# Two of four weight tiles clipped from below on ScalarE in the quantising chunks

**Profile.** One profiled execution on the slowest core, in us unless ns is written; L12 is line 12 of the kernel. 1 busy time (PEld: TensorE's weight loads), 2 busy tenths in 40 slices (PEclk: granted clock), 3 DMA queues, 4 the chain that ended last, 5 costly groups with the idle time before them and its releaser, 6 DMA issues.

```text
span 2037.2 us, 33491 instructions; the slowest of 8 cores (2007.3 to 2037.2 us)
## 1 busy us (share of the span) xinstructions
PE 1676.6 (82%) x11058; PEld 920.1 (45%) x11058; DVE 1415.6 (69%) x2250; ACT 1030.6 (51%) x1812; POOL 259.0 (13%) x393
## 2 busy tenths in 40 slices
PE   0558878777777777763399999999999999999997
PEld 0245545455444445441145444444444444544443
DVE  3257656666788877772277777877777778777774
ACT  2266767666666666660144445445454454444542
POOL 0002222122222222230000000000000000000000
PEclk9788989898888888986699999999999999999998
DMA  7356767767666667666601101101011010110100
GB/s 235 106 188 215 245 226 229 226 222 226 212 206 208 204 209 208 208 218 157 163 5 39 42 22 42 38 25 42 22 42 42 22 42 22 42 42 22 42 21 22
DMA packets 70201, 241.90 MB, mean 119 GB/s; under 512 B 8720, under 2 KB 18064, under 8 KB 65552
## 3 DMA queue, kind: packets, MB, share of 16 engines
q1 hardware_dynamic: 47808, 160.58, 24.6%
q0 software_dynamic: 22224, 79.18, 12.3%
HBM read 200.93 MB, written 42.47 MB: 119 GB/s over the span
## 4 chain that ended last, share of the span: by engine, by line
PE 59%; DVE 12%; DMA 12%; ACT 7%; issue 7%; POOL 1%; DVEq 0%; SPq 0%; ACTq 0%; POOLq 0%
PE F L755 21%; PE F1a L738 11%; PE F1b L738 11%; PE KO L564 4%; DMA s_wst<-w2T 3%; PE QBb L579 3%; DVE s_wmk L944 2%; DMA s_E<-lts 2%; DMA s_wst<-w1T 2%; DVE s_wqo L948 2%; PE TPa L721 2%; DMA s_b1x<-b 2%; DMA pts<-s_ltp 2%; PE TPb L721 2%; PE F1a L742 1%
## 5 line engine op out<-in xcount | busy, mean ns | idle before, releaser
L755 PE MATMUL F<-s_w2r,s_qhfm 128*128 128x512 fp8e4 x2048 | 464.2, 380 | 0.5 <-ACT s_qhfm L1341 0.5
L755 PEld LDWEIGHTS F<-s_w2r,s_qhfm 128*128 128x128 bf16 x2048 | 195.5, 98 | 213.9 <-issue 3.0
L738 PE MATMUL F1a<-s_w1r,s_qxfm 128*128 128x512 fp8e4 x1024 | 245.9, 384 | 5.0 <-ACT s_qxfm L1341 5.0
L738 PE MATMUL F1b<-s_w1r,s_qxfm 128*128 128x512 fp8e4 x1024 | 241.9, 379 | 0.0
L664 PE MATMUL KO<-s_wo,s_Yfm 128*128 128x512 bf16 x512 | 135.0, 424 | 56.9 <-ACT s_Yfm L1259 42.8
L1351 ACT ACTIVATE s_gel<-F1a,s_c1col 128x1024 f16<-128x1024 f32 x64 | 71.1, 1111 | 197.3 <-PE F1a L742 197.3
L1238 ACT ACTIVATE s_E<-s_E,s_ebias 128x128 f32<-128x128 f32 x512 | 156.0, 388 | 21.7 <-POOL s_E L475 21.6
L738 PEld LDWEIGHTS F1a<-s_w1r,s_qxfm 128*128 128x128 bf16 x1024 | 101.0, 99 | 128.7 <-issue 10.7
L738 PEld LDWEIGHTS F1b<-s_w1r,s_qxfm 128*128 128x128 bf16 x1024 | 98.9, 98 | 113.5
L564 PE MATMUL KO<-s_wk,s_xnT 128*128 128x512 bf16 x512 | 134.5, 422 | 15.9 <-DVE s_ksm L844 13.3
L1050 DVE TENSOR_REDUCE s_sm<-s_gel 128x1 f32<-128x4096 f16 x32 | 141.4, 4420 | 3.5
(11 more groups left out here) (175 smaller groups left out, 2897.2 us busy)
## 6 DMA issues: line engine op xcount, KB each, us to landing
s_E<-lts SPq DMA_DIRECT2D x32, 1024.0 KB, 8.3
s_wst<-w1T POOLq DMA_DIRECT2D x64, 512.0 KB, 7.6
s_wst<-w2T POOLq DMA_DIRECT2D x64, 512.0 KB, 8.0
s_xin<-x SPq DMA_DIRECT2D x32, 512.0 KB, 5.4
s_Pb<-pts SPq DMA_DIRECT2D x64, 256.0 KB, 8.3
s_xres<-x SPq DMA_DIRECT2D x32, 512.0 KB, 6.0
x2s<-s_xres SPq DMA_DIRECT2D x32, 512.0 KB, 8.7
s_xq<-x2s SPq DMA_DIRECT2D x32, 512.0 KB, 4.1
```

The lines of the kernel that those rows point to most:

```text
L738: i = e.matmul(F1[n % 2][:, half * 512:(half + 1) * 512], qxfm[c % 2][:, kc * 128:(kc + 1) * 128], w1r[:, lo:lo + 512], start=(kc == 0), s ...
L755: i = e.matmul(F2[:, eh * 512:(eh + 1) * 512], qhfm[:, kc * 128:(kc + 1) * 128], w2r[:, kc * D + eh * 512:kc * D + (eh + 1) * 512], start= ...
```

**Starting point.**

| what | value |
|---|---|
| time, median of 3 runs | 2036.8 us |
| profiled execution, its own time | 2038.81 us |
| its span (slowest core) | 2037.2 us (cores 2007.3 to 2037.2) |
| TensorE, VectorE, ScalarE, GpSimd busy | 82%, 69%, 51%, 13% of the span |
| the same from 710 to 770 us (quantising chunks) | 46.9, 49.1, 40.2, 18.1 of 60 us |

**Reference program.**

```python
def weight_quant_fake(w):
    scale = 1.0 / jnp.clip(jnp.mean(jnp.abs(w)), EPS, None)
    return jnp.clip(jnp.round(w * scale), -1.0, 1.0) / scale
# attention, for each token t and head:
S = r * S + (1.0 - r) * jnp.einsum('bhv,bhk->bhvk', v_t, k_t)
y_t = jnp.einsum('bhv,bhvk->bhk', q_t, S)
# feed-forward part
h = layernorm(x, ln1_w, ln1_b)
h = bitlinear(h, w1, b1)
h = jax.nn.gelu(h, approximate=False)
h = layernorm(h, ln2_w, ln2_b)
out = bitlinear(h, w2, b2)
```

**Patch.** For odd tiles ScalarE makes a second pass over the rounded tile, in place: it adds 1 - BIGM and takes the positive part. VectorE then has one pass for such a tile, which clips from above at 2, takes 1 off and writes fp8. Even tiles stay as they were. One more constant is set at the start, in a free column of `smo`.

```diff
     sum_at = {c: list(range(5 * (c - 1), min(64, 5 * c))) for c in range(1, 14)}
+    clipped_by_scalar = lambda n: n % 2 == 1
     quant_at = {c: list(range(4 * (c - 14), 4 * (c - 13))) for c in range(14, 30)}
...
             k = 64 + n
             e.wait_ge(wr_ready, n + 1)
             L.settle()
-            step(e.tensor_scalar(wmk[:], wst[k % 5][:], -BIGM, 1.0, ALU.add, ALU.min))
             if n >= 4:
                 e.wait_ge(wqo_st[n % 4], 16 * (n // 4))
+            if clipped_by_scalar(n):
+
+                L.done(e.tensor_scalar(wqo[n % 4][:], wst[k % 5][:], 2.0, -1.0, ALU.min, ALU.add,
+                                       saturate=False), fw_q)
+                return
+            step(e.tensor_scalar(wmk[:], wst[k % 5][:], -BIGM, 1.0, ALU.add, ALU.min))
             L.settle()
             L.done(e.tensor_scalar(wqo[n % 4][:], wmk[:], -1.0, None, ALU.max, saturate=False), fw_q)
...
         step(e.memset(bigm[:], BIGM))
+        step(e.memset(smo[:, 2:3], 1.0 - BIGM))
...
             w = wst[k % 5][:]
+            if clipped_by_scalar(n):
+                step(e.activation(w, w, AF.Identity, bias=bigm[:], scale=swcol[:, n // 32:n // 32 + 1]))
+                L.settle()
+                L.done(e.activation(w, w, AF.Relu, bias=smo[:, 2:3]), wr_ready)
+                return
             L.done(e.activation(w, w, AF.Identity, bias=bigm[:],
                                 scale=swcol[:, n // 32:n // 32 + 1]), wr_ready)
```

**Predicted.** The prediction took VectorE to bound the sixteen quantising chunks, whose gains or losses reach the end in full. Saved passes and ScalarE's delays summed to about -1 us, no change: 2036 us, range 2024 to 2050 us.

**Effect.** The kernel needs nearly the same time, 0.2% less.

With the change the kernel took 2031.27 us (median of 21 runs, against 2036.24 us before, also 21 runs). The ratio is 0.998, with a 95% interval of 0.9972 to 0.9989: 2 to 6 us faster, two tenths of a per cent.

What follows compares the result with a forecast made beforehand.

Steps and rivals of the forecast that it cites:

- VectorE bounds these chunks, and a pass saved there is worth its time: Sixteen quantising chunks: VectorE is fullest; one pass fewer for two tiles saves 1.6 us a chunk, 26 us if all on path.
- The added pass costs 1.33 us a tile on ScalarE: Each clipped tile: a 1.24 us pass plus about 0.1 us of waiting on ScalarE, 43 us in all.
- In a gating chunk the first clipped tile delays the gate norm, for which VectorE already waits: Gating chunks: the first clipped tile precedes the gate norm in ScalarE's queue, so VectorE starts its tiles 1.33 us late.
- A gating chunk loses 1.0 us, and 0.3 us are won where there is no input norm: Gating chunks: five lose about 1.0 us each, with the last clipped tile late; two without input norm win 0.3 us each.
- An even chunk wins 0.5 us: Eight even chunks, with no norm waited for: VectorE could end up to 0.8 us sooner, taken as 0.5 us each.
- The chunks at the end behave like the others: Last chunks of the sixteen: chunk 28 counted as an even chunk at -0.5 us, the last one near -1 us.
- The sum: Sixteen quantising chunks: five at +1.0, two at -0.3, eight at -0.5, the last near -1, about -1 us in all.
- The slower rival: Every quantising chunk: VectorE waits for both clipped tiles, paying 2.66 against 1.6 us; 17 us slower, 2054 us; no separate chance.

Runs made afterwards that it cites:

- VectorE's part alone: Against the changed kernel, ScalarE's second pass left out, VectorE keeping one pass for odd tiles, which are then not clipped from below: 2011.71 us, ratio 0.9901.

**Why the prediction was right, and which of its terms were not.**

The main cause of the outcome: the change trades 0.69 us passes of VectorE for 1.15 us passes of ScalarE, and in the sixteen quantising chunks (14 to 29) both lie on the path, VectorE's in all but the last two and ScalarE's above all in the gating chunks (the odd ones up to 27, which compute the gates). With VectorE's shorter form alone (ScalarE's added pass left out, so that odd tiles were not clipped from below) the kernel took 2011.71 us, 1.0% less than before. With ScalarE's added pass alone (VectorE keeping two passes) it took 2048.62 us, 0.8% more. Together they took 2031.27 us, 0.2% less. The gain was there, and most of it was given back.

**VectorE bounds these chunks, and a pass saved there is worth its time.** The prediction said 1.6 us a chunk, if nothing is paid: 26 us at most. Right: without the added ScalarE pass the sixteen chunks were 21.7 us shorter. The prediction had no term for the wait for a store that the diff moves ahead of each tile's first pass; it lengthens the gap there by 0.07 us a tile, 4.4 us in all by estimate, and no run isolates it.

**The added pass costs 1.33 us a tile on ScalarE.** Nearly right. The added pass took 1.15 us in place of the 1.24 us assumed, and a tile clipped on ScalarE 2.38 us from its start to the next operation's, against 1.14 us for an unchanged one: 1.24 us more.

The Trainium skill, "ScalarE: Activation LUTs", section "Rules for kernel authors", advises VectorE and not ScalarE for `relu`, `max` and `min`. This trace agrees in direction: the pass that was removed took 0.69 us on VectorE, the one that replaced it 1.15 us on ScalarE. The same page, section "Table sets: the hidden batching unit", says that `relu` is in every table set; the trace agrees, with two table loads of 1.28 us in the kernel before and after.

**In a gating chunk the first clipped tile delays the gate norm, for which VectorE already waits.** Right, and it decided the outcome. VectorE's wait for the gate norm (`s_rnk`) rose from 1.38 to 2.63 us in each gating chunk with an input norm, and from 12.2 to 19.7 us over six gating chunks. With only the last tile of each chunk clipped on ScalarE, the wait fell back to 11.9 us and the kernel took 2018.97 us, 0.7% less than before. So clipping the first odd tile on ScalarE loses nearly all that clipping the last one wins: the sixteen chunks were 11.7 us shorter without it, though VectorE then has one more pass in each.

**A gating chunk loses 1.0 us, and 0.3 us are won where there is no input norm.** Right for the first: five chunks at +1.0 us each on average; the two others won only 0.1 us each. The prediction had VectorE wait a second time only for the last tile. That wait came in two parts, 0.81 us for the gates' logarithm, which it does not name, and 0.52 us for the last tile.

**An even chunk wins 0.5 us.** Mis-sized: 1.1 us on average in chunks 14 to 26. The prediction set the last tile's delivery near 785.0 us in a chunk that VectorE left at 787.2 us, and let VectorE end at most 0.8 us sooner. But only one pass of 0.69 us follows that delivery, so that its own figures give an end near 785.7 us, 1.5 us sooner. The wait for the last tile was 0.46 us in the chunk read, and on average 1.1 of the 1.6 us remained.

**The chunks at the end behave like the others.** Wrong. The prediction gave -0.5 us to chunk 28, as to every even chunk, and about -1 us to chunk 29. They took +1.2 and -0.1 us. VectorE has holes there: in chunk 28 its wait for the third tile rose from 2.45 to 3.72 us, by about the length of one added pass of ScalarE, so that ScalarE's passes came on top and VectorE's saving brought little or nothing.

**The sum.** Forecast about -1 us (its terms add up to -0.6 us); the sixteen chunks gave -1.3 us in the profiled executions, which is not clear of the scatter between cores. That the sum came so near was luck: the even chunks 14 to 26 gave 3.9 us more than forecast and the last two chunks 2.6 us less. That nothing much would change was no luck, since the two large terms, the passes saved and the delayed gate norm, were right. The time of the slowest core fell by more than these chunks give, by 4 us, and why was not settled. In the profiled executions the slowest core, 7.5 us faster, won 2.7 us before chunk 14, 0.8 us in the sixteen chunks, and 3.3 us between the last residual pass and the end (1090.0 us before, 1086.7 us after), which the change does not touch. The mean span of the eight cores was 2018.5 us with the change and 2019.4 us without, but these were timed on two different occasions.

**The slower rival** (VectorE waiting for both clipped tiles in every chunk, 2054 us) did not come. It needs the even chunks to lose too, and they do not compute the gate norm: with the change made in the even chunks alone the kernel took 2025.98 us, 0.4% less than before.

**What to carry to other kernels.**

Before work moves from a full engine to one with idle time, look in the receiver's queue for small operations whose results the full engine waits for. A pass put ahead of such an operation cost its whole length here (a wait of 1.38 us became 2.63 us), however much idle time the receiver had later. Read that per kind of step, and not as shares over a stage; here one kind of chunk lost most of what the other won. Moving only the last tile of each chunk, behind which no such operation stands, brought 14 us where moving both brought 4. And look at everything that a diff moves: here a wait changed its place as well, and no run shows what it cost.

**What the runs showed of the hardware.**

A pass of VectorE that takes 0.69 us took 2.30 us while GpSimd's mask ran: in an even chunk after the change, the `s_wqo` pass of a first tile that began at 777.04 us ended at 779.34 us, 0.55 us after this GpSimd operation (timeline of GpSimd, after) ended at 778.79 us.

```profile
776.60 2.19 POOL L476 TENSOR_SCALAR_AFFINE_SELECT s_E<-s_E 128x2048 f32<-128x2048 f32 x1 [0.80 <-DMA s_E<-lts]
```

The Trainium skill, "SBUF — State Buffer", section "Who interferes with whom", says that VectorE in its two-port modes and GpSimd share a port pair that one of them holds for a whole instruction. This trace agrees as far as it goes: the pass, begun while the mask ran, did not end until the mask had. In which mode it ran no row shows. Moving the tiles in time moves this collision as well: in the same chunk before, it fell on the first pass of the third tile (2.30 us from 782.48 us).

From 500 to 700 us the granted clock of TensorE, as the mean over the cores, was higher the shorter the chunks were: 0.828 with ScalarE's pass alone (27.4 us a chunk), 0.848 before (26.4), 0.854 with the change (26.3), 0.855 with the change in the even chunks alone (26.0), 0.870 with only the last tile clipped on ScalarE (25.6) and 0.879 with VectorE's part alone (25.0). From 700 to 880 us the order does not hold: 0.853 with ScalarE's pass alone, 0.850 before. The same K projection, in an even chunk of core 3, first before and then with only the last tile clipped (timelines of TensorE):

```profile
766.69 4.55 PE L564 MATMUL KO<-s_wk,s_xnT 128*128 128x512 bf16 x16
```

```profile
701.00 3.62 PE L565 MATMUL KO<-s_wk,s_xnT 128*128 128x512 bf16 x16
```

These two are far apart; as the mean of the even chunks 14 to 26 on all cores the projection took 4.18 us before and 3.78 us with only the last tile clipped. VectorE waits for the transposes behind it, in such a chunk 1.88 us on average before and 1.37 us with only the last tile clipped. So 0.5 us of the 1.3 us that such a chunk won came from this wait, and the one pass saved is worth 0.8 us. Over the seven even chunks this is most of what the gain has above the passes (13.0 us against 8 us expected). With VectorE's part alone the wait was 1.46 us (21.7 us against 17 us expected). That a quicker projection shortens the wait is not shown: with the whole change the projection was quickest, 3.61 us, and the wait was 1.83 us. Why the wait got shorter stays open.
